# The last stage of an int8 feed-forward layer: x added by TensorE for half of each batch and by GpSimd for the other half

## What was changed

Four things change. TensorE makes the x product for the first half of each batch only; for the second half VectorE writes the scaled result to a buffer of two slots (`scaled`, in memory that the last stage no longer uses), and GpSimd adds it to x in `x_sb`. `share` therefore divides only the first half of x. In the first batch ScalarE rounds three blocks and VectorE three. Each batch's output leaves in two stores of 256 KB.

```diff
         @block.sync
             def step(t):
-                sp.wait_ge(outs, count)
-                sp.dma_start(out_dram[t.n], m.x_sb[:, bass.ds(t.times(TB), TB), :]).then_inc(written, 16)
+                sp.wait_ge(outs, first)
+                sp.dma_start(out_dram[t.n][:, 0:2, :], m.x_sb[:, bass.ds(t.times(TB), 2), :]).then_inc(written, 16)
+                sp.wait_ge(added, second)
+                sp.dma_start(out_dram[t.n][:, 2:TB, :], m.x_sb[:, bass.ds(t.times(TB, 2), 2), :]).then_inc(written, 16)
...
         @block.gpsimd
             def share(b):
-                here = m.x_sb[:, b * TB:(b + 1) * TB, :]
-                nc.gpsimd.tensor_tensor(here, here, out_step[:].unsqueeze(1).broadcast_to([P, TB, D]), ALU.mult).then_inc(shares, 1)
+                here = m.x_sb[:, b * TB:b * TB + 2, :]
+                nc.gpsimd.tensor_tensor(here, here, out_step[:].unsqueeze(1).broadcast_to([P, 2, D]), ALU.mult).then_inc(shares, 1)
...
+            def step(t):
+                wait(pool, outs, t.times(2, 2))
+                here = m.x_sb[:, bass.ds(t.times(TB, 2), 2), :]
+                nc.gpsimd.tensor_tensor(here, here, scaled[:, t.slot2], ALU.add).then_inc(added, 1)
...
         @block.scalar
             def down_step(t):
-                for i, rows in enumerate(SIZES[:DVE_ROUNDS]):
+                first = isinstance(t.it, int) and t.n == 0
+                for i, rows in enumerate(SIZES[:FIRST_ROUNDS if first else DVE_ROUNDS]):
...
         @block.vector
             def scale_out(t, half):
                 wait(dve, down, t.times(2, half + 1))
-                nc.vector.tensor_tensor(m.x_sb[:, bass.ds(t.times(TB, 2 * half), 2), :], ps_o[half][:].rearrange("p (k d) -> p k d", d=D),
+                if half:
+                    wait(dve, added, t.times(1, -1))
+                here = scaled[:, t.slot2] if half else m.x_sb[:, bass.ds(t.times(TB), 2), :]
+                nc.vector.tensor_tensor(here, ps_o[half][:].rearrange("p (k d) -> p k d", d=D),
                                         out_step[:].unsqueeze(1).broadcast_to([P, 2, D]), ALU.mult).then_inc(outs, 1)
...
+            def first_integers(t):
+                for i in range(FIRST_ROUNDS, IB):
+                    here = part(h_sb, SIZES[i], i, i + 1, t)
+                    nc.vector.tensor_scalar(here, here, h_step[0:SIZES[i], i:i + 1], MAGIC, ALU.mult, ALU.add).then_inc(last_rounded, 1)
+                cuts = ((P, FIRST_ROUNDS, IB - 1), (SIZES[-1], IB - 1, IB), (P, 0, FIRST_ROUNDS))
+                for n, (rows, lo, hi) in enumerate(cuts):
+                    if lo:
+                        dve.wait_ge(last_rounded, hi - FIRST_ROUNDS)
+                    else:
+                        dve.wait_ge(h_rounded, FIRST_ROUNDS)
+                    nc.vector.tensor_scalar(hq[0:rows, t.slot, lo * S:hi * S], part(h_sb, rows, lo, hi, t), -MAGIC, QMAX,
+                                            ALU.add, ALU.min).then_inc(h_shifted, 1)
+                for n, (rows, lo, hi) in enumerate(cuts):
+                    here = hq[0:rows, t.slot, lo * S:hi * S]
+                    dve.wait_ge(h_shifted, n + 1)
+                    nc.vector.tensor_scalar(here, here, -QMAX - 1, None, ALU.max).then_inc(h_clamped, 1)
...
         @block.tensor
                 for half in range(2):
                     wait(pe, outs, t.times(2, half - 1))
                     for k in range(2):
-                        nc.tensor.matmul(ps_o[half][:, k * D:(k + 1) * D], per_step[:], m.x_sb[:, bass.ds(t.times(TB, 2 * half + k), 1), :].rearrange("p t d -> p (t d)"),
-                                         start=True, stop=False)
+                        if half == 0:
+                            nc.tensor.matmul(ps_o[half][:, k * D:(k + 1) * D], per_step[:], m.x_sb[:, bass.ds(t.times(TB, k), 1), :].rearrange("p t d -> p (t d)"),
+                                             start=True, stop=False)
                         if half == 0 and k == 0:
-                            wait(pe, h_clamped, t.times(2, 2))
+                            wait(pe, h_clamped, t.times(2, 3))
...
```

More of the change, by code:

```diff
@@ L1873, in int8_ffn @@
         y_sb = m.c_sb
+        scaled = m.c_sb[:].rearrange("p t d -> p (t d)")[:, 0:4 * D].rearrange("p (u k d) -> p u k d", u=2, d=D)
         q = sb("q", [P, TB, D], BF16)
@@ L1903, in int8_ffn @@
         h_rounded, h_clamped, h_shifted = m.sem("h_rounded"), m.sem("h_clamped"), m.sem("h_shifted")
-        down, outs, written = m.sem("d_down"), m.sem("d_outs"), m.sem("d_written")
+        down, outs, added, written = m.sem("d_down"), m.sem("d_outs"), m.sem("d_added"), m.sem("d_written")
         last_rounded = m.sem("h_last_rounded")
@@ L1911, in int8_ffn @@
         TURN_AFTER, STORE_AFTER = 2, (3, 4)
-        DVE_ROUNDS = IB - 1
+        DVE_ROUNDS, FIRST_ROUNDS = IB - 1, 3
         def part(ap, rows, lo, hi, t):
@@ L1920, in step @@
             def step(t):
-                count = t.times(2, 2)
-                count = count if isinstance(count, int) else sp.to_reg(count)
-                sp.wait_ge(outs, count)
-                sp.dma_start(out_dram[t.n], m.x_sb[:, bass.ds(t.times(TB), TB), :]).then_inc(written, 16)
+                first, second = (n if isinstance(n, int) else sp.to_reg(n) for n in (t.times(2, 1), t.times(1, 1)))
+                sp.wait_ge(outs, first)
+                sp.dma_start(out_dram[t.n][:, 0:2, :], m.x_sb[:, bass.ds(t.times(TB), 2), :]).then_inc(written, 16)
+                sp.wait_ge(added, second)
+                sp.dma_start(out_dram[t.n][:, 2:TB, :], m.x_sb[:, bass.ds(t.times(TB, 2), 2), :]).then_inc(written, 16)
             steps(sp, step, B, 2, 0, 0)
-            sp.wait_ge(written, 16 * B)
+            sp.wait_ge(written, 32 * B)
         @block.gpsimd
@@ L1956, in _ @@
             share(B - 1)
+            def step(t):
+                wait(pool, outs, t.times(2, 2))
+                here = m.x_sb[:, bass.ds(t.times(TB, 2), 2), :]
+                nc.gpsimd.tensor_tensor(here, here, scaled[:, t.slot2], ALU.add).then_inc(added, 1)
+            steps(pool, step, B, 2, 0, 0)
         @block.scalar
@@ L2081, in integers @@
                     if n == 0:
-                        wait(dve, h_rounded, t.times(DVE_ROUNDS, hi))
+                        wait(dve, h_rounded, t.times(DVE_ROUNDS, hi - DVE_ROUNDS + FIRST_ROUNDS))
                     else:
-                        wait(dve, last_rounded, t.times(1, 1))
+                        wait(dve, last_rounded, t.times(1, IB - FIRST_ROUNDS))
                     nc.vector.tensor_scalar(hq[0:rows, t.slot, lo * S:hi * S], part(h_sb, rows, lo, hi, t), -MAGIC, QMAX,
@@ L2088, in integers @@
                     here = hq[0:rows, t.slot, lo * S:hi * S]
-                    wait(dve, h_shifted, t.times(2, n + 1))
+                    wait(dve, h_shifted, t.times(2, n + 2))
                     nc.vector.tensor_scalar(here, here, -QMAX - 1, None, ALU.max).then_inc(h_clamped, 1)
             def down_step(t):
-                if t.inside():
+                if isinstance(t.it, int) and t.n == 0:
+                    first_integers(t)
+                elif t.inside():
                     integers(t)
@@ L2155, in down_step @@
                             last = nc.tensor.matmul(ps_o[half][:, k * D:(k + 1) * D], hq[0:rows, t.slot, i * S + tok:i * S + tok + P], m.down_w[0:rows, i, :],
-                                                    start=False, stop=(i == IB - 1))
+                                                    start=(half == 1 and i == 0), stop=(i == IB - 1))
                     last.then_inc(down, 1)
```

## The program it belongs to

```python
def _act_fake_quant(x, clip_factor):
    scale = sigmoid(clip_factor) * max(abs(x)) / 127
    return clip(round(x / scale), -128, 127) * scale

def _weight_fake_quant(w):
    scale = max(abs(w), axis=1, keepdims=True) / 127
    return clip(round(w / scale), -128, 127) * scale

xq   = _act_fake_quant(layernorm(x), clip_x)
gate = einsum('bsh,ih->bsi', xq, _weight_fake_quant(w_gate))     # I = 704
up   = einsum('bsh,ih->bsi', xq, _weight_fake_quant(w_up))
h    = _act_fake_quant(silu(gate) * up, clip_down)               # one scale for all batches
x    = x + einsum('bsi,hi->bsh', h, _weight_fake_quant(w_down))
```

## The kernel as it stood

| what | us |
|---|---|
| median of 3 runs | 1056.63 (1055.29 to 1061.12) |
| the profiled execution, its time | 1056.45 |
| the profiled execution, its span | 1054.7 |
| step size of h known, ScalarE begins to round (L1993) | 997.66 |
| first integer product of the last stage (L2155) | 1004.14 |
| last scaling by VectorE begins (L2069) | 1050.44 |

### One profiled run, no edit

The page is one execution under the profiler, slowest core; times in us unless marked ns, Lnnn a source line. Parts: engine busy times, 40 slices in busy tenths (PEclk is TensorE's granted clock), DMA queues, the critical chain, the costliest instruction groups (busy, mean ns, idle before and its releaser), DMA issues. The chain is left out here.

```text
span 1054.7 us, 19823 instructions
## 1 busy us (share of the span) xinstructions
PE 851.3 (81%) x6178; PEld 507.4 (48%) x6178; DVE 803.7 (76%) x1467; ACT 629.8 (60%) x1216; POOL 440.9 (42%) x399
## 2 busy tenths in 40 slices
PE   0188999999999983788998698499999997268598
PEld 0144555555555532355555453376666675223255
DVE  4676888888888885477887755648888888859875
ACT  4146877877877764556664365765555557246590
POOL 4735666667667210354444310333333330089300
PEclk9998999999999986799999999598998998579889
DMA  9335434444434300000000020000000000000012
GB/s 317 91 78 144 102 87 95 97 88 95 98 87 97 72 1 1 1 1 1 1 0 1 4 88 7 1 1 2 2 1 0 0 1 1 0 1 1 0 60 99
DMA packets 109573, 48.14 MB, mean 46 GB/s; under 512 B 73273, under 2 KB 104633, under 8 KB 109513
## 3 DMA queue, kind: packets, MB, share of 16 engines
q1 hardware_dynamic: 43464, 43.19, 14.5%
q10 hardware_dynamic: 66048, 4.20, 3.9%
HBM read 34.26 MB, written 12.58 MB: 44 GB/s over the span
## 5 line engine op out<-in xcount | busy, mean ns | idle before, releaser
L566 ACT ACTIVATE probs<-ps_exp,tile_scale 128x512 f32<-128x512 f32 x320 | 209.5, 683 | 83.5 <-PE ps_exp L627 79.7
L374 DVE TENSOR_REDUCE rowmax<-ps_max 128x2 f32<-128x256 f32 (+3 forms) x256 | 199.5, 806 | 24.4 <-PE ps_max L611 23.5
L609 PE MATMUL ps_max<-ks,qs 96*128 96x384 f16 (+3 forms) x512 | 132.6, 316 | 56.3 <-DMA ks<-scratch 49.3
L626 PE MATMUL ps_exp<-qs,ks 98*128 98x384 f16 (+3 forms) x512 | 138.1, 310 | 8.9 <-ACT probs L566 8.1
L1074 POOL TENSOR_TENSOR square<-relu 128x512 f32<-128x512 f32 x64 | 77.0, 1206 | 100.0 <-ACT relu L1042 95.6
L1596 ACT ACTIVATE gate_sb<-c_g,a_t 128x128 f32<-128x128 f32 x256 | 73.0, 369 | 62.0 <-PE c_g L1790 58.3
L611 PE MATMUL ps_max<-mask_qk,ident 128*128 128x128 bf16 x512 | 105.6, 229 | 0.0
L627 PE MATMUL ps_exp<-mask_kq,ident 128*128 128x128 bf16 x512 | 98.3, 224 | 0.0
L609 PEld LDWEIGHTS ps_max<-ks,qs 96*128 96x128 f16 x512 | 51.2, 102 | 90.3 <-issue 51.0
L626 PEld LDWEIGHTS ps_exp<-qs,ks 98*128 98x128 f16 x512 | 50.8, 99 | 90.0 <-issue 41.5
L640 PE MATMUL ps_out<-probs,vs 128*32 128x512 f32 (+3 forms) x1024 | 90.9, 451 | 2.6 <-issue 1.5
(11 more groups left out here) (354 smaller groups left out, 1980.1 us busy)
## 6 DMA issues: line engine op xcount, KB each, us to landing
scratch<-parts SPq DMA_DIRECT2D x32, 256.0 KB, 2.0
qs<-scratch SPq DMA_DIRECT2D x64, 128.0 KB, 3.3
c_sb<-in_ctx SPq DMA_DIRECT2D x8, 512.0 KB, 8.8
x_sb<-in_x SPq DMA_DIRECT2D x8, 512.0 KB, 8.8
vs<-in_ctx ACTq DMA_DIRECT2D x32, 128.0 KB, 3.9
ks<-scratch SPq DMA_DIRECT2D x32, 128.0 KB, 3.5
ks<-scratch SPq DMA_DIRECT2D x64, 64.0 KB, 3.3
out<-x_sb SPq DMA_DIRECT2D x8, 512.0 KB, 2.9
```

Of the source, the lines that this page charges most:

```text
L374: nc.vector.tensor_reduce(rowmax[:, t.slot2, :].rearrange("p (g i) -> p g i", i=QB)[:, 2 * h:2 * h + 2, i], ps_max[n % 2][:, :, 0:P * (i + ...
L566: nc.scalar.activation(probs[:, prob_slot(t, e), :], ps_exp[e % 2][:], ACT.Exp, scale=tile_scale[:, t.slot:t.slot + 1]).then_inc(exp_done, 1)
L609: nc.tensor.matmul(o, qs[0:MAX_AT, t.slot, g, P * i:P * (i + 1)], ks[0:MAX_AT, t.slot, g, 0:P * (i + 1)], start=True, stop=False)
L626: nc.tensor.matmul(o, ks[:, t.slot, g, P * j:P * (j + 1)], qs[:, t.slot, g, P * j:POS], start=True, stop=False)
```

## On the chip

About level: a run takes 0.48% less time than it did.

The changed kernel takes 1053.43 us (median of 20 runs, 1046.92 to 1056.49) against 1057.28 us before (20 runs beside them, 1054.25 to 1061.89). The ratio is 0.9952 with a 95% interval from 0.9937 to 0.9967: faster, by 0.3 to 0.6%. Within the 20 runs of the changed kernel the time goes with the mean granted clock of the execution: the 8 with 0.918 to 0.924 took 1046.92 to 1051.19 us, the 12 with 0.913 to 0.916 took 1051.67 to 1056.49 us.

A forecast was written before the change was run, and what follows sets the result against it. TensorE alone bounds the last stage at 5.56 us per batch; after the change VectorE's 4.44 us does. Gains 7.8 + 1.3 + 1.5 + 0.8 - 1.2 = 10.2 us, less 1 us for waits: 1056.6 - 9.2 = 1047.4 us, between 1043.5 and 1053.5.

The forecast's parts named there:

- the largest term: Last stage, seven batches after the first: period set by VectorE's 4.44 us, gaining 1.1 us per batch, 7.8 us.
- the case that was given 0.82: Whole kernel: the changed kernel is faster by over 0.5%, chance 0.82.
- the one that was given 0.12: Whole kernel: the changed kernel's time stays within 0.5% of the time before, chance 0.12.
- The step that failed: Last stage: adds before the last have a whole period to finish, so VectorE's 4.44 us sets the pace.
- The rival: Last stage: adds and VectorE's rounding hold each other up, 6.1 us per batch, ending at 1058.6 us; slower given 0.06.
- TensorE's saving: Last stage: one x product pair fewer per batch saves 1.26 us, so TensorE needs 4.30 us instead of 5.56.
- this allowance: Last stage: 1 us taken off the gain for waits between TensorE and VectorE, now almost equally loaded.
- The first batch: Last stage, first batch: with slower products, dropping its x product pair gives about 1.3 us.
- The start of the last stage: Before the first integer product: VectorE takes two of ScalarE's five roundings, an estimated 1.5 us saved.
- The stage ahead: Gate and up stage: GpSimd's halved x scaling no longer paces, but VectorE is nearly full; 0.8 us gained.
- The end: After the last scaling: a GpSimd add precedes the last store, losing about 1.2 us; the smaller store is uncounted.

## Looking back

### Why the prediction was right about the sign and wrong about where the time is

The forecast was 1047.4 us, a gain of 9.2 us: 9.1 us in the last stage, 1.5 us at its start, 0.8 us in the stage ahead of it, a loss of 1.2 us at the end, and 1 us off for waits between TensorE and VectorE. Measured were 1053.43 us against 1057.28 us, a gain of 3.9 us. The main cause of the measured outcome: TensorE's shorter work was worth some 5 us less than it could be, because GpSimd's new add falls on VectorE's rounding and the two hold each other up, which brings the period of a batch only to 5.34 us where it had been 5.56 us. With the same adds moved to VectorE's scalings the period was 4.6 us, the stretch from the first integer product to the last scaling took 38.63 us instead of 43.43 us and the kernel 1047.74 us; with no adds at all the kernel took 1045.99 us.

That the measured time lies in the forecast range, whose upper end was 1053.5 us, is largely luck: it does so by 0.07 us, with the largest term mostly gone and other terms better than forecast (1.3 us in the stage ahead, 0.6 us at the end). The gain of 0.48%, with an interval of 0.33 to 0.63%, also lies on the border between the case that was given 0.82 (faster by over 0.5%) and the one that was given 0.12.

**The step that failed.** The prediction put the cost of the add at nothing in every batch but the last, since it "has a whole period to finish", and took VectorE's 4.44 us of work per batch as the new pace. The add did finish in its period, but it cost VectorE 1.07 us: the shift on 64x512 took 1482 ns beside the add and 411 to 412 ns without it. 4.44 + 1.07 = 5.51 us by the summed rows; the instructions overlap a little at their edges, and the period was 5.34 us. So seven batches gave 1.95 us (from the second scaling of the first batch to the last scaling 38.82 us before, 36.87 us after) instead of 7.8 us.

**The rival had the mechanism and mis-sized it.** The prediction's way to a slower kernel was just this holding up, at 1.37 times VectorE's 4.44 us, 6.1 us per batch, and 1058.6 us. It spread the loss over all of VectorE's work by a ratio taken from products in another layer. What the trace shows is one wait of VectorE per batch, 1.07 us, which is less than one add of 1.26 us. A bound by the add's own length, 4.44 + 1.26 = 5.70 us per batch, would have come closer.

The page "SBUF — State Buffer" of the Trainium skill, under "Who interferes with whom", says that only the port pair that VectorE shares with GpSimd causes contention and that it is an exclusive lock; under "SBUF: two separate sides" it says that GpSimd's instructions take the pair, and VectorE's in a 2-port mode or with two SBUF inputs (these only against a GpSimd instruction that reads SBUF), whichever starts first, for the whole instruction. The trace agrees with the lock: the add takes 2.85 us for 1.26, the shift of 1.48 us beside it keeps its length, the next shift waits for the add, and the scalings, which read PSUM and one SBUF operand, take 0.68 and 0.69 us beside an add of 1.27 us. The order is less plain: the add shows its start at 1016.91 us, 0.24 us before the shift of 1.48 us at 1017.15 us, and that shift shows no delay. Which mode the shifts run in no row names.

**TensorE's saving was taken too large.** The prediction took 1.26 us off for the two x products per batch that go, 0.63 us each in the chain of waits (one shows as two instructions, x2), and had 5.56 - 1.26 = 4.30 us left. With the adds moved, TensorE takes 4.59 us from one batch's first x product to the next one's (1013.55 to 1018.14 us). The pieces of the chain are cut where one product ends, and the next has begun by then, so the starts in TensorE's timeline are the better measure (the second x product below begins at 1043.40 us, its piece of the chain at 1043.47 us). First the kernel before, then the one with the adds moved:

```profile
1042.02 0.70 PE L2148 MATMUL d_g<-x_sb,per_step 128*128 x2
1042.55 0.92 PE L2155 MATMUL d_g<-down_w,hq 128*128 128x256 bf16 x6
1043.40 0.70 PE L2148 MATMUL d_g<-x_sb,per_step 128*128 x2
```

```profile
1014.93 0.70 PE L2185 MATMUL d_g<-x_sb,per_step 128*128 x2
1015.47 2.65 PE L2192 MATMUL d_g<-down_w,hq 128*128 128x256 bf16 x18
1018.14 0.69 PE L2185 MATMUL d_g<-x_sb,per_step 128*128 x2
```

From start to start an x product takes 0.53 to 0.54 us and six integer products 0.85 us, so two x products fewer save 1.07 us and leave about 4.5 us; the other 0.1 us lies at the turn of the batches, where eighteen products take 2.67 us up to the next x product, 2.55 us by three times 0.85. Against the pace of 4.44 us that the prediction went on with, a period of 4.6 us costs 1.1 us in seven batches. That is about the 1 us that it had taken off for waits between the two engines, so this allowance held.

**The first batch** was to give 1.3 us and gave 0.92 us (7.48 us before, 6.56 us after, from the first integer product to the start of the second scaling). In the trace with all of x divided, whose last stage is the same, it took 5.66 us, with a mean granted clock of 1.00 from 1008 to 1012 us where the changed kernel's was 0.76; the 0.9 us between them go with the time at which the clock rises.

**The start of the last stage** was to come 1.5 us sooner by VectorE taking over two of ScalarE's roundings, and came 1.75 us sooner (9.20 to 7.45 us from the maxima's reduction to the first integer product). This step held.

**The stage ahead** was to give 0.8 us, because VectorE seemed nearly full there. It gave 2.14 us, and with the full division put back the stage took 75.00 us, against 74.98 us before. The direction held, the size was off: GpSimd's 7.40 us per batch (its rows of one kind start at 938.33 and 945.73 us in the kernel before) had set the pace, and with the division halved the period was 6.77 us (VectorE's products start at 959.45, 966.23 and 972.99 us in the changed kernel's chain).

**The end** lost 0.6 us, forecast 1.2 us: the closing add takes 1.26 us, and part of that came back behind it. The last store is half as large, 256 KB, with a median over the stores of 2.1 us to landing against 2.9 us for 512 KB, and the prediction had left this uncounted.

**What stays open.** The touched part became 6.1 us shorter in the traces, but the medians differ by 3.85 us. The rest lies in the layers ahead, which the diff doesn't touch: they took 919.96 us in the one trace of the kernel before, 923.96 us in the changed kernel's, 921.25 us without the adds, 922.24 us with the adds moved and 921.06 us with all of x divided. Of the 4.00 us, 3.1 us arise in one place: a row of VectorE at 592.63 us before lies at 593.53 us in the changed kernel, and one at 614.91 us lies at 618.91 us. The table by windows (core us, busy us of each engine with instructions, granted clock, DMA) has a lower granted clock there, 0.83 against 1.00, so part of the stretch ran at the lower of TensorE's two levels (1.2 GHz of 2.4). First the kernel before, then the changed one:

```profile
590.00:600.00 10.00, 7.16 (x64) 6.19 (x64) 6.86 (x13) 0.00 (x0) 0.12 (x1) 1.00 0.01 2
...
590.00:600.00 10.00, 8.02 (x59) 6.33 (x57) 6.36 (x11) 0.28 (x1) 1.02 (x1) 0.83 0.01 2
```

The stretch between the two rows took 22.28 us before and 25.38 us in the changed kernel. Without the adds it took 25.44 us, with a clock of 0.83 from 590 to 600 us too, and 22.32 us in the two other experiments, with 1.00. So these 3.1 us go with the clock of the single execution, with the adds or without them. Why the clock falls there in some executions, and whether the changed program makes it likelier, no run shows.

### What to carry to other kernels

Work moved to an idle engine is priced by what runs beside it, not by that engine's idle time: look up which instructions of the other engine it will lie over, and, as a first estimate of the most that the other engine can lose, take the length of the moved instruction per meeting (here 1.07 us were lost to an add of 1.26 us). Here one wait, which moved GpSimd's add from VectorE's rounding (SBUF to SBUF) to its scalings (from PSUM), took the kernel from 1053.43 to 1047.74 us with the same work. And price an instruction that goes by the starts of the rows around it: an x product took 0.63 us in the chain of waits, but 0.53 us from its start to the next product's.

### What the runs showed of the hardware that had not been expected

GpSimd's add did not get in at the first gap. It shows its start at 1016.91 us, during VectorE's rounding of the last block, which ends at 1017.23 us. That it lasted until 1019.76 us, with a length of 1.26 us alone, reads as if it ran only after the next VectorE instruction of 1.48 us. And the wait is hidden in durations: the profile shows VectorE without idle time in that period, and the delay can be seen only in lengths, 1482 ns against 411 ns for one form of one line, and 2.85 us against 1.26 us for the add.
